# The four parts of a row-loaded layer 1 weight are turned in three PSUM banks instead of one

**Profiler page.** One profiled execution on the slowest core, in us unless ns is written; L12 is line 12 of the kernel. 1 busy time (PEld: TensorE's weight loads), 2 busy tenths in 40 slices (PEclk: granted clock), 3 DMA queues, 4 the chain that ended last, 5 costly groups with the idle time before them and its releaser, 6 DMA issues.

```text
span 156.1 us, 2440 instructions
## 1 busy us (share of the span) xinstructions
PE 139.2 (89%) x700; PEld 103.5 (66%) x700; DVE 105.2 (67%) x175; ACT 96.8 (62%) x149; POOL 71.9 (46%) x46
## 2 busy tenths in 40 slices
PE   6789999999798897886979999999879999998893
PEld 6568877887466772664965877488655875674571
DVE  0378718966829598749464796779464894988721
ACT  4486809687936778944563957595573849657310
POOL 1322211798733839945600469745600489505000
PEclk9999999999999999998799999999999999999999
DMA  5789999999999999999999999999999850010011
GB/s 153 251 275 363 226 231 307 209 289 210 214 315 198 197 210 308 198 265 358 246 206 206 313 251 210 375 274 213 217 333 205 212 191 2 0 67 0 0 71 68
DMA packets 37447, 32.94 MB, mean 211 GB/s; under 512 B 2552, under 2 KB 28152, under 8 KB 37434
## 3 DMA queue, kind: packets, MB, share of 16 engines
q1 hardware_dynamic: 36528, 31.86, 86.3%
q10 hardware_dynamic: 826, 0.66, 1.8%
q0 software_dynamic: 80, 0.26, 0.8%
HBM read 30.68 MB, written 2.10 MB: 210 GB/s over the span
## 4 chain that ended last, share of the span: by engine, by line
SPq 32%; PE 26%; DVE 15%; issue 12%; DMA 7%; ACT 6%; ACTq 0%; DVEq 0%
SPq L269 13%; PE ps L912 10%; DMA w_own<-in_L_cond_weight_dram 6%; SPq L295 5%; DVE w_t L608 5%; SPq L248 3%; DVE m L657 3%; SPq L231 3%; PE ps_xt L796 3%; SPq L240 2%; SPq L257 2%; ACT b_stack L454 2%; PE ps L841 2%; PE ps L834 2%; PE ps L836 2%
## 5 line engine op out<-in xcount | busy, mean ns | idle before, releaser
L361 POOL TENSOR_TENSOR w_lo<-w_t,w_hi 128x1024 fp32r<-128x1024 f32 x23 | 54.5, 2385 | 24.2 <-ACT w_hi L430 24.2
L430 ACT ACTIVATE w_hi<-w_t 128x1024 fp32r<-128x1024 f32 x24 | 25.2, 1058 | 15.9 <-DVE w_t L608 14.3
L599 DVE TENSOR_TENSOR x_lo<-ps_xt,x_hi 128x512 fp32r<-128x512 f32 x24 | 16.4, 685 | 22.8 <-ACT x_hi L419 22.7
L373 POOL TENSOR_TENSOR b_stack<-b_t,b_stack 32x512 fp32r<-32x512 f32 x8 | 12.5, 1566 | 40.6 <-ACT b_stack L454 40.6
L912 PE MATMUL ps<-m,x_t 128*128 128x512 f32 x56 | 26.0, 598 | 0.9 <-ACT x_t L424 0.9
L471 ACT ACTIVATE ps_wt<-m,coeff_neg,coeff_two 128x512 f32<-128x512 int32 x32 | 24.2, 775 | 3.4 <-DVE m L657 2.7
L657 DVE TENSOR_TENSOR m<-ps_wt,w_t 128x512 f32<-128x512 f32 x32 | 21.1, 668 | 4.6 <-ACT ps_wt L471 4.5
L796 PE MATMUL ps_xt<-ident,x_n 128*128 128x128 f32 x128 | 20.0, 281 | 3.6 <-DVE x_lo L599 1.1
L608 DVE STREAM_TRANSPOSE w_t<-w_own 128x512 f32<-128x512 f32 x32 | 20.5, 682 | 2.6 <-DMA w_own<-in_L_cond_weight_dram 2.6
L796 PEld LDWEIGHTS ps_xt<-ident,x_n 128*128 128x128 f32 x128 | 15.3, 145 | 10.0 <-issue 5.6
L419 ACT ACTIVATE x_hi<-ps_xt 128x512 fp32r<-128x512 f32 x24 | 14.2, 595 | 11.3 <-PE ps_xt L796 11.3
(11 more groups left out here) (97 smaller groups left out, 234.7 us busy)
## 6 DMA issues: line engine op xcount, KB each, us to landing
w_own<-in_L_cond_weight_dram SPq DMA_DIRECT2D x40, 256.0 KB, 7.7
m<-in_mask_Bx4096x_ik_dram SPq DMA_DIRECT2D x32, 256.0 KB, 6.1
base_raw<-in_L_cond_weight_dram SPq DMA_DIRECT2D x16, 256.0 KB, 7.7
w_own<-in_L_cond_weight_dram SPq DMA_DIRECT2D x4, 512.0 KB, 6.0
x_n<-in_x_dram SPq DMA_DIRECT2D x7, 256.0 KB, 6.7
out_dram<-y_n SPq DMA_DIRECT2D x7, 256.0 KB, 6.9
base_raw<-_L_cond_base_weight_dram SPq DMA_DIRECT2D x4, 256.0 KB, 4.4
w_raw<-in_L_cond_W_dram SPq DMA_DIRECT2D x4, 256.0 KB, 8.6
```

The source lines that it names most:

```text
L361: nc.gpsimd.tensor_tensor(lo[:, a:e], t_[:, a:e], hi[:, a:e].bitcast(F32), ALU.subtract).then_inc(lo_ok, 1)
L430: nc.scalar.activation(dst[:, a:e], src[:, a:e], ACT.Copy).then_inc(ok, 1)
L599: nc.vector.tensor_tensor(xl(l, b)[:], xt_bank(l)[:], xh(l, b)[:].bitcast(F32), ALU.subtract).then_inc(x_lo_ok[l], 1)
```

**Old kernel.**

| what | value |
|---|---|
| time, median of 3 (lowest to highest) | 158.02 us (157.5 to 158.62) |
| the profiled execution: its time, its span | 158.24 us, 156.1 us |
| PE busy | 139.2 us, 89% of the span |
| DVE busy | 105.2 us, 67% |
| ACT busy | 96.8 us, 62% |
| POOL busy | 71.9 us, 46% |
| chain that ended last: SP's queue, PE, DVE, issue, DMA, ACT | 32%, 26%, 15%, 12%, 7%, 6% |

**Computes.**

```python
x = x + x @ base.T + bias0 + (x @ A[id0].T) @ B[id0].T       # layer 0, one base weight for all
x = x + x @ W1[id1].T                                        # layer 1, a weight for each batch
x = x + x @ W2[id2].T                                        # layer 2, a weight for each batch
x = x + x @ W3.T + b3 + (x @ (2 * mask - 1)) * coeff         # layer 3, a mask of signs for each batch
```

**Change tried.** A table gives each part of batches 4 and 6 a bank: 0, 2, 1, 2 and 1, 0, 2, 1. A part waits for the part ahead of it in the same bank, if there is one. The first part in a bank waits for the bank's other user: in bank 1 for the fifth copy of layer 0's result to `x1_n` (`x1_out`), in banks 0 and 2 for the additions of the signs of batch b-2. The signs of the batch before, b+1 = 4 or 6, wait for the last part in their bank.

```diff
-        def row_bank():
-            return ps_wt[1][:]
+        ROW_BANKS = {4: (0, 2, 1, 2), 6: (1, 0, 2, 1)}
+
+        def row_bank(b, k):
+            return ps_wt[ROW_BANKS[b][k]][:]
...
             def signs(b, chunks):
                 for c in chunks:
                     act.wait_ge(mask_ld[b % 3][c], 16 * (b // 3 + 1))
                     before(act, m3_ok, C * b + c - 1)
+                    if c < 2 and b + 1 in ROW_BANKS:
+                        parts = [k for k in range(C) if ROW_BANKS[b + 1][k] == 2 * c]
+                        act.wait_ge(row_lo, C * (rows1(b + 1) - 1) + parts[-1] + 1)
...
             def row_turn(b, k):
                 if b in ROWS:
-                    n = C * (rows1(b) - 1) + k
                     pe.wait_ge(w1_rows_ld[k], 16 * rows1(b))
-                    before(pe, row_lo, n)
+                    bank = ROW_BANKS[b][k]
+                    if bank in ROW_BANKS[b][:k]:
+                        pe.wait_ge(row_lo, C * (rows1(b) - 1) + ROW_BANKS[b].index(bank) + 1)
+                    elif bank == 1:
+                        pe.wait_ge(x_ok[1], 5)
+                    else:
+                        pe.wait_ge(m3_ok, C * (b - 2) + (C - 1 if bank == 0 else C))
                     for c in range(C):
                         part = as_loaded(w1_raw[b % 2])[:, k, c * P:(c + 1) * P]
-                        last = nc.tensor.transpose(row_bank()[:, c, :], part, ident[:])
+                        last = nc.tensor.transpose(row_bank(b, k)[:, c, :], part, ident[:])
                     last.then_inc(row_tp, 1)
```

More of the change, by code:

```diff
@@ L439, in row_round @@
                     act.wait_ge(mm[1], b)
-                    nc.scalar.activation(w1_hi[:, :, k * P:(k + 1) * P], row_bank(), ACT.Copy).then_inc(row_hi, 1)
+                    nc.scalar.activation(w1_hi[:, :, k * P:(k + 1) * P], row_bank(b, k), ACT.Copy).then_inc(row_hi, 1)
             def w2_round(b, h):
@@ L618, in row_rest @@
                     dve.wait_ge(row_hi, C * (rows1(b) - 1) + k + 1)
-                    nc.vector.tensor_tensor(w1_lo[:, :, k * P:(k + 1) * P], row_bank(), part.bitcast(F32),
+                    nc.vector.tensor_tensor(w1_lo[:, :, k * P:(k + 1) * P], row_bank(b, k), part.bitcast(F32),
                                             ALU.subtract).then_inc(row_lo, 1)
```

**Effect.** The edit saved 2.5% of the run time.

| what | before | after |
|---|---|---|
| time, median of 15 runs each (lowest to highest) | 158.99 us (157.5 to 164.98) | 156.63 us (153.39 to 159.4) |
| ratio after to before | | 0.9749, 95% interval 0.9699 to 0.9799 |
| the profiled execution: its time, its span | 158.24 us, 156.1 us | 155.37 us, 153.4 us |

The ratio compares undisturbed executions alone, so it is not the ratio of the two medians of the table. It stands for about 4.0 us (0.0251 x 158.99), with an interval of 3.2 to 4.8 us.

A forecast was written before the change was run, and what follows sets the result against it. From 70 us the chain of waits was taken to run through TensorE, ScalarE and VectorE, with no transfer. Gains of 0.5 + 1.6 = 2.1 us took 158.0 to 155.9, predicted as 156.0 us with a little given back; range 155.0 to 157.6.

The forecast's parts named there:

- the waits lie on the path that sets the end: TensorE's waits for the one bank in batches 4 and 6: all 2.6 us were claimed to set the end.
- but for one part no other wait takes their place: Batches 4 and 6: nothing replaces batch 6's waits; only part 2 of batch 4 was charged a new wait.
- Batch 6, forecast at 1.6 us: TensorE's waits ahead of parts 1 and 3 of batch 6 go unreplaced: 0.70 + 0.93 = 1.6 us gained.
- The new wait of part 2 of batch 4: Part 2 of batch 4 now needs the copy of layer 0's result, so starts some 0.4 us later.
- part 0 of batch 4 costs nothing: Part 0 waits for a sign addition, but layer 0 behind it waits for VectorE about as long; nothing counted.
- the count of waits: TensorE was claimed to stand still three times for the one bank, in batches 4 and 6: 2.6 us in all.
- the term of batch 4: Of the 0.93 us wait ahead of part 3 of batch 4, about 0.5 us was to remain as gain.
- strongest counter-case: Transfers set the pace again and batch 4's later turns delay ScalarE by 0.4 us: about 158.4 us; within 1% had chance 0.33.

**Why the prediction was right in kind and too small in size.**

The main cause of the measured gain is that TensorE no longer waits, before it turns (transposes) one of the four parts of a row-loaded layer 1 weight, until the part ahead of it has been subtracted out of the one PSUM bank. The stages of the profiles show 2.8 to 3.2 us of gain from it, of about 4.0 us measured. With the three banks kept and only those waits put back, the kernel took as long as before (ratio 1.0007, interval 0.994 to 1.0075); without them it took 0.9749 of the time before (interval 0.9699 to 0.9799), and in a second set of runs 0.9776 (0.9619 to 0.9932).

- The forecast held that the waits lie on the path that sets the end, and that but for one part no other wait takes their place: right. From the turn of part 2 of batch 4 to the end the kernel before took 77.23 and 77.22 us in two profiles (and 77.22 with part 0 alone turned later), the changed one 74.51 and 74.50 in two. That is 2.72 us for three waits of 0.93, 0.70 and 0.93 us (2.56 together).
- Batch 6, forecast at 1.6 us: right. With batch 6 alone in three banks that stage was 1.77 us shorter.
- The new wait of part 2 of batch 4 for the copy of layer 0's result, forecast at 0.4 us: 0.34 us in the profile. That part 0 of batch 4 costs nothing by its later turn held in the profile too: layer 0's first product started 0.15 us after VectorE had finished the layer 2 sum that it also needs (73.33 and 73.18 us), and just as much in a second profile of the kernel before, where part 0 is turned early (74.55 and 74.40 us).
- The step that failed is the count of waits: TensorE was said to stand still "three times", "2.6 us in all". It was read from one execution, in which TensorE's granted clock fell to 1.2 GHz in the products ahead of part 1 of batch 4. With these TensorE came to part 1 4.15 us after the first product of layer 0; part 0's subtraction was done after 3.36 us, and no wait showed. In a second profile of the unchanged kernel, at full clock, TensorE came after 2.74 us with the subtraction ending after 3.35; part 1 waits 0.76 us, and the waits sum to 3.3 us. So the term of batch 4 was mis-sized: forecast 0.5 us, measured 1.41 us where the clock does not fall. Of that, 0.47 us lie ahead of part 2 (the fourth wait of 0.76 goes, the new one of 0.34 comes) and 0.94 behind it. Together with batch 6 that is 3.2 us from the first product of layer 0 of batch 4 to the end (83.25 to 80.07 us, both at full clock there). Where the clock falls in both, it is 2.8 us (83.87 to 81.06); the falls need not be equally long, so this figure is the weaker one.
- The forecast's strongest counter-case, that the transfers set the pace again and nothing is gained (158.4 us), did not happen. VectorE's waits in the changed kernel from 81 to 135 us name no transfer:

```profile
DVE x_lo L606 <- ACT x_hi L422: 10.1, 6, 2.1
DVE m L664 <- ACT ps_wt L478: 1.3, 3, 0.5
DVE w_lo L626 <- ACT w_hi L443: 0.7, 2, 0.4
```

- The time: 156.0 us was forecast and 156.63 measured, inside the range of 155.0 to 157.6 us. That is luck in part: the kernel before was slower in these runs as well (158.99 instead of 158.02), and the gain, 2.0 us forecast and about 4.0 measured, came out twice as large. The stages show 2.8 to 3.2 us of it, the last at the edge of the interval (3.2 to 4.8 us).

What stays open is the rest, some 0.8 us. An estimate places it ahead of layer 0 of batch 4. Five of the six runs of the changed kernel that enter the ratio have spans of 151.5 to 152.6 us; less the 80.07 us behind the first product, they started that layer at about 71.4 to 72.5 us. The ten runs of the kernel before between 157.5 and 159.5 us, taken at a span 2.1 us shorter and with 83.25 to 83.87 us behind the first product, started it at about 71.5 to 74.1 us. In eight profiles of kernels that are alike up to about there the start came between 72.2 and 78.9 us. Whether the change makes an early start more likely, or it was chance, is not shown.

That the change gains by sparing the clock a fall, through the later turn of part 0 of batch 4, is not borne out. With part 0 alone turned late, the unchanged kernel still had the fall in that layer (ratio 0.9928, interval 0.9824 to 1.0032). Over all runs with a clock on record, the mean granted clock was below 0.999 in 25 of 42 with part 0 late and in 30 of 50 with part 0 early. In the changed kernel the runs without a fall are the short ones all the same: the five of fifteen at 1.0 took 153.39 to 154.61 us, the ten at 0.978 or 0.989 took 155.37 to 159.4 us. Which of the two brings the other is not shown.

**What to carry to other kernels.**

Where one PSUM bank is passed round TensorE, ScalarE and VectorE, the next turn into it has to wait until the others are done; give the turns another bank, even one that other work uses, and look up what its last reader is. The Trainium skill, "PSUM — Partial Sum Buffer", section "Summary: rules for kernel authors", says to target a different bank when PSUM is read while TensorE writes; the trace agrees, with 0.70 to 0.93 us for each turn that had to wait for the one bank.

Waits read from one profile are those of that execution: where the clock fell or a transfer slipped just ahead, look at how nearly a wait is hidden (here the subtraction ended only 0.79 us, 4.15 less 3.36, ahead of the turn), and count it. Compare kernels from one event to another: here spans differed by up to 6.7 us for the same or nearly the same work, while the stage from the turn of part 2 of batch 4 to the end repeated to within 0.05 us.

**What the runs showed of the hardware.**

The granted clock fell at different places in executions of one and the same kernel. Of the changed kernel, one profile has 0.76 from 8 to 12 us, the other 0.73 from 75 to 80 us. Of the kernel before, one profile has 0.78 from 70 to 75 us, the other 1.00 in the same stage, although TensorE stood idle ahead of layer 0 for 1.48 and 1.47 us. A fall stretched layer 0 of batch 4 to part 2 from 5.56 to 6.56 us in the changed kernel, but only from 6.03 to 6.64 in the kernel before, where it hid a wait of 0.76 us (the two falls need not be equally long). The Trainium skill, "TensorE: Matmul & The Clock Gate", section "What's actually happening", says that the clock is set by how busy TensorE has lately been. The falls here do come in or behind stretches with idle time: in the three profiles with part 0 turned late that had a fall in layer 0, TensorE had stood idle for 2.07, 2.53 and 3.31 us just ahead, in the one that had none for 1.49 us. But no run here shows what tells the two profiles of the kernel before apart.
